# Weighted sum of expert outputs: six of 13 groups on TensorE, and a ring of six fetched groups

**Profiler page.** The page is one execution under the profiler, slowest core; times in us unless marked ns, Lnnn a source line. Parts: engine busy times, 40 slices in busy tenths (PEclk is TensorE's granted clock), DMA queues, the critical chain, the costliest instruction groups (busy, mean ns, idle before and its releaser), DMA issues.

```text
span 5644.7 us, 84209 instructions
## 1 busy us (share of the span) xinstructions
PE 3930.6 (70%) x21307; PEld 2665.6 (47%) x21308; DVE 3041.6 (54%) x8376; ACT 1622.7 (29%) x2692; POOL 4063.0 (72%) x4217
## 2 busy tenths in 40 slices
PE   0000297557999999999955556555778888888870
PEld 0000044444555555555545555554555565555550
DVE  7789877994323323333245555554654444444448
ACT  4886475001222222222200000000334434434330
POOL 2777777777777777777777777777777777777770
PEclk9999998557999999999977776777778888988885
DMA  7232423731000000000023333335011111111126
GB/s 286 52 54 55 117 49 73 195 99 22 7 7 6 10 6 6 6 6 10 6 72 104 104 104 104 104 104 123 3 20 30 30 31 30 28 32 28 32 50 217
DMA packets 502229, 341.86 MB, mean 61 GB/s; under 512 B 374584, under 2 KB 422094, under 8 KB 500078
## 3 DMA queue, kind: packets, MB, share of 16 engines
q0 software_dynamic: 147840, 148.68, 12.3%
q1 hardware_dynamic: 304856, 112.83, 8.0%
q10 hardware_dynamic: 49430, 79.37, 4.4%
HBM read 231.84 MB, written 107.91 MB: 60 GB/s over the span
## 4 chain that ended last, share of the span: by engine, by line
PE 37%; POOL 19%; issue 18%; DVE 14%; DMA 7%; ACT 3%; DVEq 1%; ACTq 1%; POOLq 0%; SPq 0%
PE psum L1829 14%; POOL rD L823 10%; PE psum L1843 9%; POOL rH L812 7%; PE psum L1912 4%; PE psum L1770 4%; DMA rH<-xl,mring 3%; POOL rec L788 3%; DVE rO L1138 2%; DMA rD<-gat,mring 2%; PE psum L1979 2%; DVE rX L970 1%; ACT rB L1556 1%; DVE rS L1137 1%; DVE rX L1532 1%
## 5 line engine op out<-in xcount | busy, mean ns | idle before, releaser
L788 POOL DMA_INDIRECT rec<-pring,iring x1518 | 1460.7, 962 | 469.6 <-issue 469.6
L823 POOL DMA_INDIRECT rD<-gat,mring x1072 | 1018.9, 950 | 347.5 <-issue 338.2
L788 POOL DMA_INDIRECT rec<-rD,iring x782 | 779.8, 997 | 340.4 <-issue 232.8
L812 POOL DMA_INDIRECT rH<-xl,mring x832 | 800.9, 963 | 282.6 <-issue 255.7
L1912 PE MATMUL psum<-rO,rH 128*128 128x128 f32 x3328 | 615.5, 370 | 487.6 <-DMA rH<-xl,mring 430.3
L1912 PEld LDWEIGHTS psum<-rO,rH 128*128 128x128 f32 x3328 | 595.9, 282 | 507.4 <-DMA rH<-xl,mring 224.4
L1288 DVE TENSOR_TENSOR rB<-rB,psum 128x256 f32 x832 | 350.4, 421 | 479.2 <-PE psum L1912 407.4
L1196 DVE SCALAR_TENSOR_TENSOR rX<-psum,gate,rX 128x256 f32 (+1 forms) x416 | 181.1, 479 | 789.0 <-PE psum L1843 784.2
L1634 ACT ACTIVATE rH<-psum,bnf 128x512 f32<-128x512 f32 x416 | 323.7, 778 | 884.9 <-PE psum L1829 884.9
L1979 PE MATMUL psum<-rB,rS 128*128 x832 | 482.4, 721 | 4.4 <-issue 4.4
L1987 PE MATMUL psum<-rS,rH 128*128 128x256 f32 x1664 | 421.5, 411 | 3.0 <-DVE ham L1398 3.0
(11 more groups left out here) (300 smaller groups left out, 6663.3 us busy)
## 6 DMA issues: line engine op xcount, KB each, us to landing
rec<-rB SPq DMA_DIRECT2D x60, 528.0 KB, 15.0
rS<-rec ACTq DMA_DIRECT2D x120, 264.0 KB
rB<-experts_out SPq DMA_DIRECT2D x13, 2048.0 KB, 10.7
rD<-in_edge_attr SPq DMA_DIRECT2D x45, 544.0 KB
rec<-pring,iring POOLq DMA_INDIRECT x1518
rD<-gat,mring POOLq DMA_INDIRECT x1072
rH<-xl,mring POOLq DMA_INDIRECT x832
experts_out<-ham ACTq DMA_DIRECT2D x52, 256.0 KB, 2.1
```

Source lines behind the costliest of these rows:

```text
L788: pool.indirect_dma_start(into, bass.IndirectOffsetOnAxis(ap=iring[:, s, c:c + 1], axis=0), record, None).then_inc(s_sc[s], 16)
L812: pool.indirect_dma_start(rows1[:, s * SC + c, :], None, xl_d[:], bass.IndirectOffsetOnAxis(ap=mring[:, s, c * R1:c * R1 + 1], axis=0)).th ...
L823: pool.indirect_dma_start(r2[:, s, c * GW:(c + 1) * GW], None, gat_d[:], bass.IndirectOffsetOnAxis(ap=mring[:, s, c * R2:c * R2 + 1], axis ...
```

**Starting point.**

- time, median of three runs: 5641.47 us
- the profiled execution's own time: 5646.51 us
- its span (times of all rows count from its start): 5644.7 us
- busy: TensorE, VectorE, ScalarE, GpSimd: 70%, 54%, 29%, 72%
- last gather issued (GpSimd): 5505.40 us
- last edge reduction on VectorE (L1416) starts: 5518.12 us
- gates ready, first weighted sum (L1532): 5549.28 us
- last store issued: 5640.48 us
- fetch of a group (`rB<-experts_out`, SyncE): 2048.0 KB, 10.7 us median from issue to landing
- DMA share in 40 slices: `7232423731000000000023333335011111111126`
- granted TensorE clock in 40 slices: `9999998557999999999977776777778888988885`

**Reference program.**

```python
# x: the layernormed tokens; D = 256, 4 experts, hidden 512; M tokens
alpha = ee / (denom[dst] + 1e-16)                      # ee: exp of edge scores
msg = h[src] * alpha[:, :, None]
agg = segment_sum(msg, dst, num_segments=M).reshape(M, HEADS * NUM_EXPERTS) + b_gat
scores = _layernorm(agg, ln_gamma, ln_beta).reshape(M, HEADS, NUM_EXPERTS).mean(1)
topk_s, topk_i = top_k(scores, 2)
w = softmax(topk_s, axis=-1)
out = zeros_like(x)
for ei in range(4):
    g = where(topk_i == ei, w, 0.0).sum(-1)
    hh = gelu(x @ W1[ei] + b1[ei])
    out = out + g[..., None] * (hh @ W2[ei] + b2[ei])
# result: x + out
```

**Modification.** VectorE keeps groups 0, 2, 4, ..., 12. For groups 1, 3, ..., 11, ScalarE makes 16 matrices of 128 x 128 a group, each the identity scaled by one gate column; TensorE multiplies each with the fetched 128 x 256 output and sums four experts in PSUM (two banks a group), and VectorE adds the two banks to x. The ring has six buffers: three in rB, two in rS (the experts' weights, done with by then) and one in rH. SyncE fetches only after the last gathered rows have landed as well (`s_g2`), for all six.

```diff
@@ -209,8 +209,8 @@
         rB = Region("rB", KD * TPAD * P)
         big = rB.take(KD, TPAD * P)
         rB.restart()
-        YR = 3
-        yring = [rB.take(NE, TG, D) for _ in range(YR)]
+        YR = 6
+        yring = [rB.take(NE, TG, D) for _ in range(3)]
         rB.restart()
         rB.restart(FILL[0] * A0)
         hif = [rB.take(TMAX) for _ in graphs]
@@ -247,6 +247,12 @@
         empty1, empty2 = rH.take(FILL[1], R1), rH.take(FILL[2], R2)
         rH.restart()
         rows1 = rH.take(2 * SC, D)
+
+        rS.restart()
+        yring += [rS.take(NE, TG, D) for _ in range(2)]
+        rH.restart()
+        yring.append(rH.take(NE, TG, D))
+        assert len(yring) == YR
 
         rG = Region("rG", 3328)
         gw1, gw2, gw1e = rG.take(KD, GH), rG.take(KG, D), rG.take(GH, rows=EA)
@@ -282,6 +288,11 @@
         rO.restart()
         rO.restart(g0.cols)
         prow, wrep = rO.take(3, P), rO.take(D)
+
+        rO.restart()
+        rD.restart()
+        rG.restart()
+        diag = [r.take(NE * TG, P) for r in (rO, rD, rG)]
 
         rA = Region("rA", 2 * W)
         lo0 = rA.take(g0.cols)
@@ -435,6 +446,7 @@
         s_vpass = sem("dve_passed")
         s_ppass = sem("pe_passed")
         s_spass = sem("sp_passed")
+        s_apass = sem("act_passed")
         s_w = sem("weights_in")
         s_w4 = sem("weights4_in")
         s_xin = sem("x_in")
@@ -507,7 +519,11 @@
         s_fyp = sem("outputs4_psum")
         s_fyr = sem("outputs4_staged")
         s_yst = pair("outputs4_stored")
-        s_yin = [sem(f"outputs4_back{n}") for n in range(3)]
+        s_yin = [sem(f"outputs4_back{n}") for n in range(YR)]
+        s_gates = sem("gates_ready")
+        s_diag = sem("gate_diagonals")
+        s_ptail = sem("outputs4_weighed")
+        s_padd = sem("outputs4_weighed_added")
         s_comb = sem("outputs4_added")
         s_out = sem("stored")
 
@@ -727,6 +743,8 @@
             sp.wait_ge(s_fyp, GROUPS * 2 * NE)
             for b in range(2):
                 sp.wait_ge(s_yst[b], 16 * GROUPS * NE + FREE)
+            for s in range(2):
+                sp.wait_ge(s_g2[s], C2 * 16 * SC)
             for slot in range(YR):
                 fetch((None, slot), slot)
             with sp.Fori(0, ring_turns - 1) as i:
@@ -759,6 +777,8 @@
             for s in s_few:
                 pool.sem_inc(s, 2)
             pool.sem_inc(s_mask, 2)
+            pool.sem_inc(s_ptail, 6)
+            pool.sem_inc(s_padd, 3)
             pool.sem_inc(s_hc, FREE_PAIR)
             pool.iota(iota_c, [[1, CMAX]], base=0, channel_multiplier=0, allow_small_or_imprecise_dtypes=True).then_inc(s_const, 1)
             pool.iota(iota[:], [[1, P]], base=0, channel_multiplier=0, allow_small_or_imprecise_dtypes=True).then_inc(s_const, 1)
@@ -1532,10 +1552,18 @@
                         d.add(v.scalar_tensor_tensor(out=x_, in0=yring[slot][:, e, j, :], scalar=gate_, in1=x_, op0=ALU.mult, op1=ALU.add))
                 signal(s_comb)
 
+            signal(s_gates)
+
             with v.Fori(0, ring_turns) as i:
-                d.enter(i, YR * NE * TG)
-                for slot in range(YR):
+                d.enter(i, YR // 2 * (NE * TG + 2))
+                for slot in range(0, YR, 2):
                     combine((i, slot, YR), i * 16 + 16, slot)
+                    for b in range(2):
+                        v.wait_ge(s_ptail, i * YR + (slot + b + 7))
+                        x_ = X[:, bass.ds(past((i, slot + 1, YR), TG, 2 * b), 2), :]
+                        d.add(v.tensor_tensor(x_, x_, bank[slot + b].rearrange("p (t d) -> p t d", d=D), ALU.add))
+                    signal(s_comb)
+                    v.sem_inc(s_padd, 1)
             d.leave(ring_turns)
             combine((None, GROUPS - 1), 16 * ring_turns + 16, 0)
 
@@ -1736,6 +1764,16 @@
             edge_turns(a, edges)
             a.wait_ge(s_fe, 1)
             a.activation(es[:, 0:TILES, :], es[:, 0:TILES, :], ACT.Exp).then_inc(s_fx, 1)
+            a.wait_ge(s_gates, 1)
+            with a.Fori(0, ring_turns) as i:
+                for slot in range(1, YR, 2):
+
+                    a.wait_ge(s_ptail, i * YR + slot + 1)
+                    a.sem_inc(s_apass, 1)
+                    for j in range(TG):
+                        for e in range(NE):
+                            gate_ = gates[:, bass.ds(past((i, slot, YR), TG, j), 1), e:e + 1].rearrange("p a e -> p (a e)")
+                            a.activation(diag[slot // 2][:, j * NE + e, :], ident[:], ACT.Identity, scale=gate_).then_inc(s_diag, 1)
 
 
         @block.tensor
@@ -2031,6 +2069,20 @@
 
             edge_turns(pe, edges)
 
+            with pe.Fori(0, ring_turns) as i:
+                for slot in range(1, YR, 2):
+                    pe.wait_ge(s_yin[slot], i * 16 + 16)
+                    pe.sem_inc(s_ppass, 1)
+
+                    pe.wait_ge(s_padd, i * (YR // 2) + (slot // 2 + 1))
+                    pe.sem_inc(s_ppass, 1)
+                    for j in range(TG):
+                        pe.wait_ge(s_diag, i * (YR // 2 * NE * TG) + (slot // 2 * NE * TG + (j + 1) * NE))
+                        for e in range(NE):
+                            mm = pe.matmul(bank[slot - 1 + j // 2][:, j % 2 * D:(j % 2 + 1) * D], diag[slot // 2][:, j * NE + e, :], yring[slot][:, e, j, :], start=(e == 0), stop=(e == NE - 1))
+                        if j % 2:
+                            mm.then_inc(s_ptail, 1)
+
 
 # ---- launch: one core; inputs and outputs as the reference has them ----
 def kernel(**inputs):
```

**Estimate beforehand.** The prediction took the end as bound by prefetches delaying the last gathers and VectorE summing alone for 91 us; 10 us from gathers and 22 from the shared sum cut 5644.7 to 5613; predicted 5610 us, range 5597 to 5631.

**Effect.** Change in run time: -0.72%.

The changed kernel took 5602.24 us (median of four runs, 5601.62 to 5605.27) against 5640.97 us for the kernel before (four runs too): ratio 0.9928, 95% interval 0.9911 to 0.9945, so 0.7% less and well clear of no change. The forecast of 5610 us lay 8 us too high, inside its range. Timed again beside the kernel before, both on one chip, it took 5603.86 us against 5638.46: ratio 0.9941, interval 0.9927 to 0.9955; the medians lie 34.6 us apart.

The account below looks back on a forecast made before the run.

Parts of the forecast that it names:

- The gathers: Last gathers before the weighted sum: fetching after them instead of beside them gives back 10.3 us, gates at about 5539, not 5549.
- The shared sum: Weighted sum at the end: VectorE keeps seven of 13 groups, about 59 us with adds and waits instead of 91; 22 us less.
- The limit by DMA: Fetches and stores during the weighted sum: DMA becomes the limit, 7 us a group from about 5546, group 11 landing near 5592.
- TensorE's clock: TensorE's groups in the weighted sum: clock 0.50 after idling, rising within the first group; 7 us a group full, 14 at half.
- The way to the other side: Weighted sum: TensorE stays at half clock, six groups take 84 us from 5540, about 5634, no measurable gain; chance of same 0.06.

**Why the prediction was right, and where its sizes were off.**

**The main cause.** The time fell because the weighted sum was shared: VectorE alone needed 95.4 us from its first sum to the end of the program, and with six of 13 groups summed by TensorE it needs 70.2. With VectorE doing all 13 groups but everything else of the change in place (the ring of six, the later fetch), it was 94.3 us and the kernel took 5627.35 us, so the ring by itself gives about 1 us. The second, smaller cause is the fetch that now waits for the last gathered rows: put alone into the kernel before, it took 8.7 us off (5629.0 against 5637.68), and the last rows landed 3.35 us after issue instead of 12.7. Together they make 34.3 us in the traces, from the issue of the last gather to the end, and 34.6 between the medians of a comparison on one chip, where two medians of one and the same kernel lay 3.2 us apart.

**The gathers (forecast 10.3 us, measured 9.0).** The forecast said that the prefetch holds up the last gathered rows and that fetching behind them gives this back. The mechanism was right. The term was a little too large because an undisturbed last gather lands 3.3 to 3.5 us after issue, not 2.4: the 2.4 was read from a gather in mid-stream.

**The shared sum (forecast 22 us, measured 25.2 in the trace).** The forecast had VectorE keep seven groups of 7.0 us and add two banks for each of the other six, about 59 us. That was sized well: a pair of groups takes 8.64 us where nothing is waited for (7.0 for its own group, 1.6 for two adds from PSUM), and six pairs and a last group make 59. ScalarE's 16 diagonals take 4.8 us a group, not the estimated 6, and never hold anything up but the first matmul.

**The limit by DMA (right in kind, too slow in rate).** The forecast let TensorE's last group wait for its fetch, at 7 us a group, and took 365 GB/s at a DMA share of 0.99 for the ceiling. That was about the rate that the kernel before asked for: 2.6 MB for every 7.0 us of VectorE are 375 GB/s. The changed kernel moves 415 to 432 GB/s between 5550 and 5580, at shares of 1.02 to 1.04. From the first refetched group (landed at 5547.8) to the last group of TensorE's share (5579.1) the five landings come 6.2 us apart and not 7, so that the last one came 48.8 us after the first sum (5530.3), where the forecast had 53 (5592 from 5539). From its landing to the end it took 21.4 us, forecast 21. So DMA does delay the end: with half the bytes fetched, first sum to end shrank from 70.2 to 66.5 us. The Trainium skill, DMA: Bandwidth & Descriptors, section Where 436 GB/s comes from, puts the ceiling of the SBUF ports at 435 GB/s. The windows of ten microseconds here agree: the fullest read 434 GB/s (VectorE alone with the ring of six) and 435 (all six fetches early), though windows of two microseconds in the changed kernel show 442 in places.

**TensorE's clock (right for the first group, not looked at for the last ones).** The forecast had the clock low after the idle stretch and expected it to rise within the first group. It was 0.50 (1.2 GHz) to 5535, 0.92 from 5535 to 5540, and 1.00 (2.4 GHz) by the second group; the first took 9.3 us instead of 7.1, and VectorE waited 0.7 and 2.8 us for its banks. What was missed: after waiting 5.0 and 2.2 us for fetches TensorE again ran below full clock, at 0.70 and 0.81, and these groups took 10.2 and 8.9 us. The forecast had 7 to 8 us for the last of them.

**The way to the other side.** The strongest rival was that TensorE stays at half clock throughout, with six groups of 14 us each. The price fits: from 5531 to 5535, at 0.50, eight of a group's 32 matmul records took 3.6 us, which makes 14 for the group. But it did not come to that, as the clock was back within the first group. No run held TensorE at half clock for a whole group.

**What lay outside the sum.** The forecast counted from the one profiled execution of before, whose last gather was issued at 5505.4. A second profile of the same kernel has 5493.5, with the same 139.2 us behind it. So of the 38.7 us between the first medians (5640.97 and 5602.24) some 4 us are most likely chance of the stretch ahead, and of the 8 us by which the forecast was too high, about 3 belong to the sizes above: 105.0 us from the last issue to the end against the 107.6 that the forecast implied (5505.4 to 5613).

**A step of mine that fell.** For the changed kernel with all six fetches issued early, ahead of the last gathers, I expected the rows to be held for 20 us, as if they stood behind all bytes. It took 5619.31 us; the last rows landed after 16.2 us, against 12.7 with the three early fetches of the kernel before and 3.5 with the fetch behind them, and 12.6 us were lost from the last issue to the end. Some 4.5 MB of the fetches were still to come when the rows had landed. The Trainium skill, DMA: Bandwidth & Descriptors, section Queues, rings and completion order, says that each DMA engine takes turns between its queues packet by packet. By that rule rows need not wait for the fetches queued beside them to end, and this trace agrees. Why the delay is 9 to 13 us all the same, for gathers of some 10 KB each, was not measured here; that each gather stands behind earlier ones on its own queue, issued 1.25 us apart, is one possibility.

**What to carry to other kernels.**

Before sharing one engine's work with an idle one, sum what the first keeps, and then ask which transfer the faster pace now needs sooner: here the stretch would have been 66.5 us with half the bytes, and the full fetches made it 70.2. Start a bulk prefetch only when the last small gathers on the path have landed, if it can still be done in time; here that one wait was worth 9 us. Split two profiles at a common event before adding up differences: the stretch ahead of that event differed by 11.9 us between two profiles of one and the same kernel here.

**What the runs showed of the hardware.**

A DMA share near 1.00 is no rate. At that share the engines moved 254 to 281 GB/s while gathers of rows were in flight, 347 to 390 in the steady ring of the kernel before (a fetch and a store for every 7 us), and 415 to 435 in most windows with several groups queued (ten microseconds each, shares of 0.98 to 1.05). The kernel with VectorE alone and the ring of six shows two of them, ahead of the gates and in the ring:

```profile
5520.00:5530.00 10.00, 0.00 (x0) 0.00 (x0) 9.28 (x22) 0.00 (x0) 0.00 (x0) 0.50 1.01 434
...
5550.00:5560.00 10.00, 0.00 (x0) 0.00 (x0) 9.31 (x25) 0.00 (x0) 0.00 (x0) 0.50 0.98 374
```

What makes the share full at the lower rates was not tested.
